# A deformable convolution's 36 terms: one strided reduction on VectorE in place of two additions and a reduction

### What is the reference?

```python
N, H, W, C = (8, 56, 56, 128); GROUP = 4; P = 9
def bilinear_sample(img, iy, ix, H, W):
    ...
    return corner(y0, x0, (1 - wy1) * (1 - wx1)) + corner(y0, x0 + 1, (1 - wy1) * wx1) \
         + corner(y0 + 1, x0, wy1 * (1 - wx1)) + corner(y0 + 1, x0 + 1, wy1 * wx1)
def dcn_core(x_proj, offset, mask_sm):
    ...
    samp = bilinear_sample(img, iy, ix, Hin, Win)
    samp = samp.reshape(N, GROUP, H, W, P, Cg)
    return jnp.einsum('nghwpc,nhwgp->nhwgc', samp, mask_sm).reshape(N, H, W, C)
```

### What does the change do?

The two corner additions go. One `tensor_reduce` reads the whole weighted slot, 128x4608, in the order group, channel, term, and sums 36 terms, 32 elements apart, into each of the 128 values of `y`.

```diff
                 dve.wait_ge(weighted, FIRST + t + 1)
                 dve.sem_inc(dve_passed, 1)
                 step.restart()
-                corners = ring[:, bass.ds(t % RING, 1)].rearrange("p o (e x) c -> p (o e) (x c)", x=CORNERS)
-                for width in (2 * CG, CG):
-                    step.did(dve.tensor_tensor(corners[:, :, 0:width], corners[:, :, 0:width],
-                                               corners[:, :, width:2 * width], ALU.add))
-                    step.wait()
                 dve.tensor_reduce(
                     y[:, k % BLK % 2].rearrange("p (g c) -> p g c", g=G),
-                    corners[:, :, 0:CG].rearrange("p (g e) c -> p g c e", g=G), AX.X, ALU.add)\
+                    ring[:, bass.ds(t % RING, 1)].rearrange("p o (g e) c -> p (o g) c e", g=G), AX.X, ALU.add)\
                     .then_inc(y_made, 1)
```

### What does the profiler show before the change?

The page is one execution under the profiler, slowest core; times in us unless marked ns, Lnnn a source line. Parts: engine busy times, 40 slices in busy tenths (PEclk is TensorE's granted clock), DMA queues, the critical chain, the costliest instruction groups (busy, mean ns, idle before and its releaser), DMA issues.

```text
span 9224.1 us, 70341 instructions
## 1 busy us (share of the span) xinstructions
PE 5496.6 (60%) x19826; PEld 3056.7 (33%) x19826; DVE 4820.7 (52%) x11154; ACT 2369.3 (26%) x5042; POOL 6917.8 (75%) x6899
## 2 busy tenths in 40 slices
PE   4446675555755576455665567654767456564567
PEld 2223333333432243233332234332333233332234
DVE  4545546455455555555464545554555554544453
ACT  2222222222322232222222222221323222222222
POOL 6777777777777777777777777777777777777772
PEclk7667787777877788777787778876878777776778
DMA  7323223232332323332232323232232322222220
GB/s 102 76 64 67 71 67 74 63 72 66 70 72 66 73 64 69 72 69 68 66 76 65 72 65 73 67 71 66 65 74 69 70 66 64 69 59 66 60 61 19
DMA packets 851806, 624.54 MB, mean 68 GB/s; under 512 B 551034, under 2 KB 734562, under 8 KB 851472
## 3 DMA queue, kind: packets, MB, share of 16 engines
q0 software_dynamic: 221200, 452.53, 19.6%
q1 hardware_dynamic: 629600, 167.72, 10.7%
q10 hardware_dynamic: 672, 0.24, 0.0%
HBM read 549.38 MB, written 70.57 MB: 67 GB/s over the span
## 4 chain that ended last, share of the span: by engine, by line
POOL 65%; issue 22%; PE 5%; DMA 4%; DVE 2%; SPq 1%; ACT 0%; POOLq 0%; DVEq 0%; another core or an unknown queue 0%; ACTq 0%
POOL ring L715 65%; DMA ring<-column_table,idx_r 3%; PE bank L1471 1%; PE bank L1505 1%; DMA dense_rows<-drow 1%; PE bank L1493 1%; PE bank L1399 0%; SPq L500 0%; DVE ring L1032 0%; PE bank L1568 0%; DVE ring L1044 0%; PE bank L1633 0%; PE bank L1656 0%; DMA wts_r<-corner_weight 0%; SPq L530 0%
## 5 line engine op out<-in xcount | busy, mean ns | idle before, releaser
L715 POOL DMA_INDIRECT ring<-column_table,idx_r x6860 | 6893.7, 1005 | 2141.3 <-issue 2065.7
L1032 DVE TENSOR_TENSOR ring<-ring,bank 128x4608 f32<-128x4608 f32 x196 | 970.6, 4952 | 1929.2 <-POOLq L726 1928.3
L1460 PE MATMUL bank<-ident,xh 112*128 112x112 f32 x224 | 56.4, 407 | 1659.7 <-DVE xh L962 1659.7
L1471 PE MATMUL bank<-kT,qT 128*112 128x448 f32 (+3 forms) x1792 | 766.9, 577 | 35.5 <-ACT qT L822 35.4
L1505 PE MATMUL bank<-pT,xh 112*128 112x448 f32 (+3 forms) x1792 | 774.2, 514 | 17.6 <-ACT pT L836 15.7
L1044 DVE TENSOR_TENSOR ring<-ring 128x2304 f32<-128x2304 f32 (+1 forms) x392 | 767.3, 1957 | 31.3 <-remote 22.0
L1493 PE MATMUL bank<-qT,kT 128*112 128x448 f32 (+3 forms) x1792 | 750.4, 504 | 1.2 <-ACT qT L830 1.2
L1157 DVE RECIPROCAL rinv<-bank 112x2 f32<-112x2 f32 x112 | 18.5, 165 | 1259.7 <-PE bank L1518 1259.7
L836 ACT ACTIVATE pT<-bank 112x448 f32<-112x448 f32 (+3 forms) x896 | 451.7, 506 | 820.5 <-PE bank L1493 642.3
L1568 PE MATMUL bank<-xpad,diag 128*128 128x448 f32 x1008 | 507.2, 668 | 237.5 <-ACT xflat L853 188.8
L915 ACT ACTIVATE arena<-bank,gate 112x128 f32<-112x128 f32 x1792 | 482.5, 372 | 461.6 <-PE bank L1656 182.6
(11 more groups left out here) (188 smaller groups left out, 7415.6 us busy)
## 6 DMA issues: line engine op xcount, KB each, us to landing
ring<-column_table,idx_r POOLq DMA_INDIRECT x6860
xflat<-dense_rows SPq DMA_DIRECT2D x56, 406.0 KB
column_table<-proj SPq DMA_DIRECT2D x196, 112.0 KB
corner_weight<-wts_s SPq DMA_DIRECT2D x56, 252.0 KB
wts_r<-corner_weight SPq DMA_DIRECT2D x196, 72.0 KB
hT<-dense_rows SPq DMA_DIRECT2D x224, 56.0 KB
tin<-tokens SPq DMA_DIRECT2D x56, 224.0 KB, 3.0
out<-xn SPq DMA_DIRECT2D x56, 224.0 KB, 8.4
```

Of the source, the lines that this page charges most:

```text
L715: pool.indirect_dma_start(ring[:, r, e * CORNERS:(e + 1) * CORNERS, :].rearrange("p s c -> p (s c)"), None, source, bass.IndirectOffsetOnA ...
L1032: dve.tensor_tensor(corners, corners, wts_p.unsqueeze(2).broadcast_to([128, GP * CORNERS, CG]), ALU.mult)\
L1471: ins = pe.matmul(scores[0:TT, 0:n], qT[:, q * TT:(q + 1) * TT], kT[:, c, 0:n], start=True, stop=(c < j))
```

### How fast was the old version?

| | |
|---|---|
| time, median of 3 runs | 9231.05 us (9226.34 to 9231.32) |
| the profiled execution's own time | 9225.88 us |
| its span | 9224.1 us |
| GpSimd busy | 6917.8 us, 75% of the span |
| TensorE busy | 5496.6 us, 60% |
| VectorE busy | 4820.7 us, 52% |
| ScalarE busy | 2369.3 us, 26% |
| share of the 16 DMA engines: gathers' queue, other queue | 19.6%, 10.7% |
| a gather on GpSimd: shortest, median, longest | 938, 944, 3301 ns |
| corner additions: 128x2304 (x196), 128x1152 (x196) | mean 2557 ns, 1358 ns |

### Did it help?

Change in run time: -4.0%.

The change takes the kernel from 9,229.0 us (9,226.34 to 9,231.32) to 8,862.1 us (8,856.78 to 8,866.99): ratio 0.9602, 95% interval 0.9586 to 0.9619. On another chip, where the two were timed side by side again, it was 9,212.1 to 8,874.3 us, ratio 0.9635 (0.9621 to 0.9648).

What follows compares the result with a forecast made beforehand. The prediction took GpSimd's gathers to bound the kernel: 9,231 us, less 343 us of gather time held by the corner additions, plus 2 us at the end, made 8,890 us, between 8,850 and 8,975 us.

Steps and rivals of the forecast that it cites:

- What sets the pace: Whole kernel: GpSimd's 6,860 gathers set the order of work; VectorE's sums are off the path, with 9.8 us idle a tile.
- What the additions cost: Gathers beside the two corner additions: these hold GpSimd back 1.75 us a tile, 343 us over 196 tiles.
- That a reduction holds nothing: Gathers beside VectorE's strided sum: the reduction does not hold GpSimd back; a gather beside it took 0.95 us.
- How long the new reduction is: VectorE's new sum of 4,608 elements a tile: 4.9 to 8.5 us, against 6.1 us for the old three instructions.
- The end: After the last gather: the longer reduction adds some 2 us to the kernel.
- the gathers' term: GpSimd's gathers over all 196 tiles: 343 us come off its path when the corner additions go.
- The way to the other side: New reduction holds GpSimd as the additions do, 4.1 us a tile in place of 1.9: 9,660 us; chance of slower 0.04.

Runs made afterwards that it cites:

- the later wait: The kernel after, with GpSimd waiting for the previous tile's gathers after its tenth gather instead of its sixth: 8,869.2 us, beside 8,874.3 us.

### Why was the prediction right?

**The main cause.** VectorE's two corner additions read both inputs from SBUF, and a GpSimd gather whose request falls into such an instruction is held until it ends. (The traces put the request some 0.14 us after the gather's start.) GpSimd issues 6,860 gathers one after the other and sets the pace of the whole kernel, so every held microsecond was one of the kernel's. The strided reduction has one SBUF input and holds none. The gathers' total fell by 371.8 us (6,893.7 to 6,521.9 us), the kernel by 367 us (9,229 to 8,862).

**What sets the pace: right.** GpSimd, not VectorE, was taken as the limit. With the reduction made 3.08 us a tile shorter, by reading in memory order (it then sums other terms), the sums took 603 us less of VectorE and the kernel took 8,871 us in place of 8,874 on the same chip, no difference beyond the noise.

**What the additions cost: right, a little low.** Forecast were 1.75 us a tile, 343 us, of 418 us by which the gathers lay above their median. With each gather's excess put down to the VectorE instruction that ran when it asked, the trace puts 364 us (1.86 us a tile) on the additions and leaves 54 us (0.28 us a tile) for everything else, which had been given 0.2 to 0.4.

**That a reduction holds nothing: right.** It had been read from one 0.95 us gather beside the old, short reduction, thin ground for the step on which the direction hung. Beside the new 8 us reduction 1,215 gathers asked, of which the longest took 979 ns, and the longest gather of the kernel fell from 3,301 to 1,443 ns. The Trainium skill, SBUF — State Buffer, section Who interferes with whom, states that a `tensor_reduce` on this chip never contends with GpSimd and that a VectorE instruction with two SBUF inputs does with GpSimd's reads; the trace agrees with both, by these two numbers.

**How the additions hold a gather: not named in the prediction, shown since.** With the multiplication's weights read from SBUF instead of PSUM, and nothing else changed, gathers took up to 5,829 ns and the kernel 9,619 us. With the same additions cut into eight pieces it took 9,051 us, although the additions then took 186 us more of VectorE; beside it, before took 9,233 us. With only the first, longer addition kept it took 9,206 us, almost as long as with both: the gather that is let go asks again some 1.25 us later, when the second addition, 1.36 us long, is nearly over. A loss in proportion to the additions' time would have given about 9,320, 9,250 and 9,100 us. In the held cases the gather ended 0.8 us after the VectorE instruction, whether that was 2.6 or 5.0 us long. The Trainium skill, SBUF — State Buffer, section Summary: rules for kernel authors, puts it as the second to issue being fully blocked until the first finishes; the trace agrees for a gather behind a VectorE instruction, by these 0.8 us. That it is a read that the gather asks for is stated by the Trainium skill alone; the runs here show that it matters where the second input lies.

**How long the new reduction is: inside the bounds, at the upper one.** Forecast were 4.9 to 8.5 us, measured 8.03, which is 1.74 ns an element. The 1.84 ns of the old reduction was near it; 1.07 ns is the rate in memory order. Read that way 4,608 elements took 4.95 us, so a term 128 bytes from the last costs 3.08 / 4,608 = 0.67 ns more. The Trainium skill, Vector Engine (DVE) Microarchitecture Reference, section Measured stream behaviour on trn2, gives about 0.65 cycle for a stream that hops at every element, measured on another instruction, an XOR program; at 0.96 GHz, the clock that this section of the Trainium skill names, that is an estimate of 0.68 ns, and the trace agrees. It also says that small steps can cost more than large ones; the 0.67 ns at the step of 32 elements show nothing of it.

**The end: mis-sized, 14 us for 2; by luck another missed term cancelled it.** From the last gather to the end it took 179.5 us instead of 165.1. The reduction of the last tile is 2 us longer than the three instructions were, as forecast. The other 12 us are a later start of the last multiplication. They were offset by a gain that the forecast didn't have either, 12 us less of idle time between the gathers. What is left, 28 us between the forecast of 8,890 and the measured 8,862 us, is the size of the gathers' term, 343 us forecast and 372 measured. The later start hangs in part on the reduction's length: with the reduction in memory order, on one chip, the last multiplication started 18.5 us after the last gather in place of 22.1, and the end took 171.0 in place of 177.9 us. What makes the rest was not tested; that the order of the other work around it is fixed, and GpSimd now ends earlier against it, is only argued.

**The way to the other side: closed.** 9,660 us were named for a reduction that holds GpSimd as the additions do. It holds no gather: that is what the 1,215 beside it show. The run with the multiplication's weights in SBUF shows that such a time was real: one 5 us instruction of the wrong kind a tile took the kernel to 9,619 us.

### What carries over to other kernels?

Where GpSimd issues indirect gathers back to back and sets the pace, look at each VectorE instruction for a second input in SBUF. A slower form with one SBUF input, or with the second in PSUM, can win: here VectorE's sums went from 6.0 to 8.0 us a tile and the kernel gained 4%. If the instruction must stay, cut it: what is lost is the rest of the instruction at the moment when a gather asks, so pieces shorter than the gathers' period cost less than one long one (here 168 us in place of 364, by the traces). Before going after a wait in the list of waits, take off the gap that each instruction has anyway: 50.6 us in 143 waits held only 8 us to be had.

### What did the runs show that was not expected?

- The loss is not additive. The second addition (1.36 us) added 33 us to the loss of 331 us of the first (2.56 us), since the first leaves the next gather's request where the second is about to end.
- The held time lies below what a request at a random moment gives (4.96 us less half of the 1.25 us period is 4.3 us a tile). With its weights in SBUF the multiplication cost 3.93 us a tile. Its held gathers started a median of 1.08 us after it, near the end of the 1.25 us period. GpSimd itself releases most multiplications (128 of the 196 in that trace), right after a gather has begun, which may fix that phase; it was not tested.
- The hold does not begin with the instruction. In the same trace gathers that started up to 0.04 us after the multiplication, and so asked some 0.18 us into it, still took 0.94 to 0.96 us; those that started 0.05 us after it or later took up to 5.7 us. One that had started 0.06 us before it was held all the same, the longest of all (5,829 ns).
- An undisturbed gather had a median of 944 ns in some executions and 947 ns in others, of the same kernel too (944 in the first profile of the kernel after, 947 in the second). Over 6,860 gathers that is 21 us, 0.2% of the time, more than the later wait brought (5 us).
